# Moving a graph layer's per-edge coefficients to an earlier pass, spacing out buffer fills, and zeroing part of an accumulator on GpSimd

### What is the reference?

```python
def _L2_gnn_ref(x, bases, comps, alpha, edge_index, edge_type):
    row, col = (edge_index[0], edge_index[1])
    deg = jax.ops.segment_sum(ones, row, num_segments=n)
    deg_inv = jnp.where(deg > 0, jax.lax.rsqrt(jnp.maximum(deg, 1.0)), 0.0)
    norm = deg_inv[row] * deg_inv[col]
    h_j = x[col]
    c_e = comps[edge_type]
    hj_b = c_e[:, :, None] * h_j[:, None, :]
    msg = jnp.einsum('ebd,bdf->ef', hj_b, bases)
    msg = msg * alpha[edge_type] * norm[:, None]
    out = jax.ops.segment_sum(msg, row, num_segments=n)
    return out
...
edge_index = jnp.stack([src, dst])
x = _layernorm(x + _L0_gnn_ref(x, edge_index, L0_gnn_W, L0_gnn_b), axis=-1)
x = _layernorm(x + _L1_gnn_ref(x, edge_index, ...), axis=-1)
x = _layernorm(x + _L2_gnn_ref(x, L2_gnn_bases, L2_gnn_comps, L2_gnn_alpha, edge_index, edge_type_50), axis=-1)
x = _layernorm(x + _L3_gnn_ref(x, edge_index, edge_attr_2, ...), axis=-1)
```

### Which lines change?

It has three parts. The three coefficient operations (`edge_coefs`) move from layer 2's VectorE program to that of layer 0's pass; they read a copy of the table that is laid out once by base and then type (`comps_t`), so that the product reads contiguously, and ScalarE's queue stores each group's four coefficients over fields 4 to 7 of the same records in `rec_by_src`, which layer 2 loads anyway. The padding stores of `rows_by_dst` after the first each wait for two more rounds of four scatter groups. And 12,600 of the 25,600 columns of layer 2's accumulator are zeroed by GpSimd after layer 1's gathers, the other 13,000 by VectorE as before.

```diff
--- before.py
+++ after.py
@@ -104,10 +104,13 @@
         rel_flat = region[:, at:at + BUCKETS * BASES * FEAT]
         rel_acc = rel_flat.rearrange("p (t f) -> p t f", f=BASES * FEAT)
         at += BUCKETS * ROW
-
+        late = at + BUCKETS * FEAT
+        rel_late = region[:, BUCKETS * FEAT:late]
+        rel_ahead = region[:, late:LAYERS]
+
+        comps_t = region[:, LAYERS:LAYERS + BASES * RELS].rearrange("p (b r) -> p b r", b=BASES)
         rows8 = region[:, at:at + WAVE * GROUP * ROW].rearrange("p (r u k) -> p r u k", r=WAVE, u=GROUP)[:, :, :, 0:XROW]
-        kind_at = LAYERS
-        assert kind_at + GROUP * RELS * (1 + BASES) <= max(NAT + FILL_CHUNKS * XROW, LAYERS)
+        kind_at = at + WAVE * GROUP * ROW
         kind_hot = region[:, kind_at:kind_at + GROUP * RELS].rearrange("p (u r) -> p u r", u=GROUP)
         kind_at += GROUP * RELS
         kind_coef = region[:, kind_at:kind_at + GROUP * BASES * RELS].rearrange("p (u b r) -> p u b r", u=GROUP, b=BASES)
@@ -131,7 +134,7 @@
         pos_f = sb("pos_f", [P, KEYS, RING * GROUP])
         pos_i = sb("pos_i", [P, KEYS, RING * GROUP], I32)
         pos_row = sb("pos_row", [P, KEYS, RING * GROUP], I32)
-        coefs = sb("coefs", [P, RING, GROUP, BASES])
+        coefs = sb("coefs", [P, 2, GROUP, BASES])
         deg_part = sb("deg_part", [P, 2, PAIRS_OF_GROUP])
         ones16 = sb("ones16", [P, P], BF16)
         upper16 = sb("upper16", [P, P], BF16)
@@ -202,6 +205,7 @@
         PAD_S_COLS = RING * GROUP * P // SREC
         S_FILLS = -(-CHUNKS // PAD_S_COLS)
         ROW_FILLS = -(-CHUNKS // FILL_CHUNKS)
+        FILL_PACE = NAT_GROUPS // RING * 4 // 5 // ROW_FILLS
         ROWS_LOADED = 10
         WLOADS = 10 + ROWS_LOADED + RING * GROUP
         NAT_ROUNDS = [-(-(NAT_GROUPS - q) // RING) for q in range(RING)]
@@ -230,6 +234,7 @@
         s_keys = sem("keys_loaded")
         s_kinds = sem("kinds_loaded")
         s_wload = sem("weights_loaded")
+        s_relz = sem("relation_sums_zeroed")
         s_x = sem("x_loaded")
         s_xpad = sem("x_pad_rows_zeroed")
         s_seen = sem("vector_seen")
@@ -248,6 +253,7 @@
         s_key_done = sem("key_totals_raised")
         s_block = sem("position_steps")
         s_coef = sem("coef_steps")
+        s_cstored = [sem(f"coefs_stored{h}") for h in range(2)]
         s_prefix_in = sem("prefix_in")
         s_prefix_out = sem("prefix_out")
         s_attr = sem("attr_summed")
@@ -408,6 +414,7 @@
         n3b = NodeLoop(n3a)
         s_bn_in = sem("bn_in")
         s_bn_out = sem("bn_out")
+        presets += [(s, 16) for s in s_cstored]
         s_tables = sem("tables_ready")
         s_stored = sem("tables_stored")
         s_mu_in = sem("mu_in")
@@ -543,6 +550,8 @@
             sp.wait_ge(s_tables, 2)
             sp.dma_start(y_table[0:PAD_NODE, :].rearrange("(t p) f -> p t f", p=P), ln_tmp).then_inc(s_stored, 16)
             sp.wait_ge(s_stored, 48)
+            for h in range(2):
+                sp.wait_ge(s_cstored[h], 16 * (GROUPS // 2) + 16)
             stage_records(p2, stS, recS_view)
             sp.wait_ge(s_tables, 3)
             sp.dma_start(q_table[0:PAD_NODE, :].rearrange("(t p) f -> p t f", p=P),
@@ -643,6 +652,7 @@
                         gather(i, q)
 
             gather_rows(p1a, stD, xp_table, ROW)
+            pool.memset(rel_ahead, 0.0).then_inc(s_relz, 1)
             gather_rows(p2, stS, y_table, FEAT)
 
             def gather_q(i, r):
@@ -685,6 +695,9 @@
             act.wait_ge(s_tmpl, 4)
             for c0 in range(0, CHUNKS, FILL_CHUNKS):
                 c1 = min(CHUNKS, c0 + FILL_CHUNKS)
+                if c0:
+
+                    act.wait_ge(s_nscat[0], 64 * (c0 // FILL_CHUNKS * FILL_PACE))
                 act.dma_start(rows_dram[0:P * CHUNKS, :].rearrange("(p c) k -> p (c k)", p=P)[:, c0 * XROW:c1 * XROW],
                               fill_flat[:, 0:(c1 - c0) * XROW]).then_inc(s_rfill, 16)
 
@@ -754,7 +767,11 @@
                 act.activation(G[:, q, :, 0:FEAT], banks[q % 2].rearrange("p (u f) -> p u f", u=GROUP), ACT.Copy
                                ).then_inc(s_rows, 1)
 
-            pipeline(act, [(turn_back, 1), (take_rows, 0)])
+            def store_coefs(i, q):
+                act.wait_ge(s_coef, 12 * i + (3 * q + 3))
+                act.dma_start(recS_dram.rearrange("(p c) k -> p c k", p=P)[:, ds(16 * i + 4 * q, 4), SREC - BASES:SREC],
+                              coefs[:, q % 2]).then_inc(s_cstored[q % 2], 16)
+            pipeline(act, [(turn_back, 1), (take_rows, 0), (store_coefs, 0)])
             feed(n0, [X, acc])
             take_root(TILES)
             feed(n1a, [X])
@@ -779,13 +796,12 @@
 
             def scale_hot(i, q):
                 act.wait_ge(p2.hot, when(i, q, 1))
-                act.wait_ge(s_coef, 12 * i + (3 * q + 3))
                 for u in range(GROUP):
 
                     act.wait_ge(p2.used, 16 * i + (4 * q + u + 5))
                     for b in range(BASES - 1):
                         ins = act.activation(wide[:, u, b, :], hot[:, q, u, :], ACT.Copy,
-                                             scale=coefs[:, q, u, b:b + 1])
+                                             scale=stS[:, q, u, 4 + b:5 + b])
                     ins.then_inc(p2.scaled, 1)
             pipeline(act, [(scale_hot, 0)])
             feed(n2, [rel_acc[:, :, b * P:(b + 1) * P] for b in range(BASES)], turn=False)
@@ -1198,7 +1214,6 @@
             then(dve.memset(G[:, :, :, FEAT:FEAT + 1], 1.0))
 
             dve.wait_ge(s_wload, 16 * WLOADS)
-            then(dve.tensor_tensor(comps, comps, alpha.unsqueeze(2).to_broadcast([P, RELS, BASES]), ALU.mult))
             then(dve.tensor_scalar(sign_row, rows["gamma3"], 0.0, 2.0, ALU.is_ge, ALU.mult))
             then(dve.tensor_scalar(sign_row, sign_row, -1.0, None, ALU.add))
             then(dve.tensor_tensor(size_row, rows["gamma3"], sign_row, ALU.mult))
@@ -1219,6 +1234,9 @@
             dve.wait_ge(s_prefix_out, 3)
             then(dve.tensor_scalar(attr_mean, banks[3][:, 0:2], 1.0 / E, None, ALU.mult))
             dve.wait_ge(s_fill, 16 * S_FILLS)
+            dve.wait_ge(s_rfill, 16 * ROW_FILLS)
+            then(dve.tensor_tensor(comps_t, comps.rearrange("p r b -> p b r"),
+                                   alpha.unsqueeze(1).to_broadcast([P, BASES, RELS]), ALU.mult))
             dve.wait_ge(s_maps, 32)
 
             iota4 = iota.unsqueeze(1).to_broadcast([P, GROUP, P])
@@ -1259,16 +1277,18 @@
                                 ).then_inc(s_payload, 1)
 
             def edge_coefs(i, q):
+                dve.wait_ge(s_staged[q], p0.staged(i))
                 dve.tensor_tensor(kind_hot, iota[:, 0:RELS].unsqueeze(1).to_broadcast([P, GROUP, RELS]),
                                   stS[:, q, :, KIND:KIND + 1].to_broadcast([P, GROUP, RELS]), ALU.is_equal
                                   ).then_inc(s_coef, 1)
                 shape = [P, GROUP, BASES, RELS]
                 dve.wait_ge(s_coef, 12 * i + (3 * q + 1))
                 dve.tensor_tensor(kind_coef, kind_hot.unsqueeze(2).to_broadcast(shape),
-                                  comps.rearrange("p r b -> p b r").unsqueeze(1).to_broadcast(shape), ALU.mult
+                                  comps_t.unsqueeze(1).to_broadcast(shape), ALU.mult
                                   ).then_inc(s_coef, 1)
                 dve.wait_ge(s_coef, 12 * i + (3 * q + 2))
-                dve.tensor_reduce(coefs[:, q], kind_coef, AX_X, ALU.add).then_inc(s_coef, 1)
+                dve.wait_ge(s_cstored[q % 2], 32 * i + (16 * (q // 2) + 16))
+                dve.tensor_reduce(coefs[:, q % 2], kind_coef, AX_X, ALU.add).then_inc(s_coef, 1)
 
             def add_degrees(i, q):
                 tiles = load_tiles(mapS, i, q)
@@ -1280,7 +1300,7 @@
                     dve.wait_ge(s_degadd, 8 * i + (2 * q + j + 2))
                     to = degs[:, ds(tiles[j], 1), 0:1]
                     dve.tensor_tensor(to, to, deg_part[:, q % 2, j:j + 1].unsqueeze(1), ALU.add).then_inc(s_degadd, 1)
-            pipeline(dve, [(hot_of(p0, stS, free_when_turned(p0)), 2), (copy_payload, 1),
+            pipeline(dve, [(hot_of(p0, stS, free_when_turned(p0)), 2), (edge_coefs, 1), (copy_payload, 1),
                            (add_degrees, 0)])
             dve.wait_ge(s_degadd, 2 * GROUPS + 2)
             then(dve.memset(acc_flat, 0.0))
@@ -1470,7 +1490,8 @@
             then(dve.tensor_tensor(ln_tmp, Xt, over_rows(dinv), ALU.mult))
             dve.sem_inc(s_tables, 1)
             dve.wait_ge(s_stored, 48)
-            then(dve.memset(rel_flat, 0.0))
+            dve.wait_ge(s_relz, 1)
+            then(dve.memset(rel_late, 0.0))
 
             def add_relations(i, q):
                 tiles = load_tiles(mapS, i, q)
@@ -1483,14 +1504,13 @@
 
                 dve.wait_ge(p2.hot, when(i, q, 1))
                 dve.wait_ge(p2.used, 16 * i + (4 * q + 4))
-                dve.wait_ge(s_coef, 12 * i + (3 * q + 3))
```

(4 more changed lines are left out.)

### What does the profiler show before the change?

The page is one execution under the profiler, slowest core; times in us unless marked ns, Lnnn a source line. Parts: engine busy times, 40 slices in busy tenths (PEclk is TensorE's granted clock), DMA queues, the critical chain, the costliest instruction groups (busy, mean ns, idle before and its releaser), DMA issues. The chain is left out here.

```text
span 14972.9 us, 239987 instructions
## 1 busy us (share of the span) xinstructions
PE 9329.5 (62%) x54568; PEld 7106.7 (47%) x54569; DVE 8766.1 (59%) x22591; ACT 3417.1 (23%) x9097; POOL 8502.9 (57%) x8473
## 2 busy tenths in 40 slices
PE   4660003555556768888878875777777677777665
PEld 2330002444445557777767763444444444444454
DVE  7771002333336767777767768999999422222598
ACT  2000001222220021111112223666666322222000
POOL 2777777777771047777710004777777477777200
PEclk7665555555559989999999997999998999999997
DMA  8000001111116634444454431111123233333553
GB/s 331 19 7 16 7 7 40 56 56 56 56 56 154 160 71 108 108 108 108 108 82 90 91 73 38 49 49 49 49 49 46 64 106 105 105 105 105 120 148 95
DMA packets 1531990, 1216.28 MB, mean 81 GB/s; under 512 B 840374, under 2 KB 1223724, under 8 KB 1527340
## 3 DMA queue, kind: packets, MB, share of 16 engines
q0 software_dynamic: 270720, 462.07, 13.4%
q1 hardware_dynamic: 1131836, 407.74, 12.3%
q10 hardware_dynamic: 129392, 345.99, 6.1%
HBM read 723.23 MB, written 484.31 MB: 81 GB/s over the span
## 5 line engine op out<-in xcount | busy, mean ns | idle before, releaser
L636 POOL DMA_INDIRECT gathered<-y_table,staged_src x1712 | 1929.3, 1127 | 2069.1 <-DMA staged_src<-rec_by_src 1546.0
L636 POOL DMA_INDIRECT gathered<-xp_table,staged_dst x1712 | 1643.9, 960 | 1405.5 <-issue 1284.0
L655 POOL DMA_INDIRECT gathered<-q_table,staged_rounds x1712 | 1679.6, 981 | 715.9 <-issue 601.2
L607 POOL DMA_INDIRECT rec_by_src<-staged_nat x1612 | 1589.9, 986 | 757.5 <-issue 472.0
L1231 DVE TENSOR_TENSOR hot<-iota,staged_src 128x512 bf16<-128x512 f32 (+1 forms) x856 | 589.6, 689 | 2401.6 <-DMA staged_src<-rec_by_src 2401.6
L617 POOL DMA_INDIRECT rows_by_dst<-gathered,staged_src x1712 | 1652.2, 965 | 532.8 <-issue 473.6
L988 PE MATMUL bank<-wide,gathered 128*128 128x384 f32 x3424 | 1470.5, 557 | 737.8 <-DVE sq L1487 611.1
L953 PE MATMUL bank<-ident,gathered 128*128 128x128 f32 x13696 | 1654.9, 280 | 427.0 <-DMA gathered<-xp_table,staged_dst 417.2
L953 PEld LDWEIGHTS bank<-ident,gathered 128*128 128x128 f32 x13696 | 1576.3, 192 | 496.0 <-issue 435.8
L787 ACT ACTIVATE wide<-hot,coefs 128x128 f32<-128x128 f32 x5136 | 1548.6, 387 | 958.3 <-DVE coefs L1271 898.3
L1374 DVE CUSTOM_DVE_ANT_0 wide<-bank,hotT 128x256 f32<-128x256 f32 x3424 | 1248.1, 421 | 588.5 <-PE bank L953 348.9
(11 more groups left out here) (270 smaller groups left out, 17060.1 us busy)
## 6 DMA issues: line engine op xcount, KB each, us to landing
xp_edges<-gathered ACTq DMA_DIRECT2D x428, 264.0 KB
gathered<-xp_edges SPq DMA_DIRECT2D x428, 264.0 KB, 2.8
region<-rows_by_dst SPq DMA_DIRECT2D x428, 262.0 KB, 3.1
rows_by_dst<-region ACTq DMA_DIRECT2D x28, 3930.0 KB, 97.0
hidden<-wide ACTq DMA_DIRECT2D x428, 256.0 KB, 2.1
wide<-hidden SPq DMA_DIRECT2D x216, 256.0 KB, 2.8
gathered<-hidden SPq DMA_DIRECT2D x212, 256.0 KB, 3.1
rows_by_dst<-gathered,staged_src POOLq DMA_INDIRECT x1712, 2.3
```

What stands on the lines that cost most here:

```text
L607: pool.indirect_dma_start(out=recS_dram, out_offset=offset(stN[:, q, u, SREC:NREC].bitcast(I32)), in_=stN[:, q, u, 0:SREC], in_offset=None ...
L636: pool.indirect_dma_start(out=G[:, q, u, 0:width], out_offset=None, in_=table, in_offset=offset(st[:, q, u, 0:1].bitcast(I32))).then_inc(s ...
L655: pool.indirect_dma_start(out=G[:, q, u, 0:FEAT], out_offset=None, in_=q_table, in_offset=offset(stM[:, h, q, u, 0:1].bitcast(I32))).then_ ...
```

### What were the times without the change?

| | |
|---|---|
| time, median of 3 runs | 15015.61 us (15011.18 to 15020.14) |
| the profiled execution: its own time, its span | 14974.65 us, 14972.9 us |
| busy: TensorE, VectorE, GpSimd, ScalarE | 62%, 59%, 57%, 23% |
| layer 0's pass, 2500 to 3000 us, busy: TensorE, VectorE, GpSimd | 262.6, 176.1, 379.7 of 500 us, granted clock 0.50 |
| layer 2's pass, 10000 to 11000 us, busy: TensorE, VectorE, GpSimd, ScalarE | 745.4, 956.5, 787.3, 631.5 of 1000 us, granted clock 0.90 |

### Faster or slower?

The edit hardly moved the run time (+0.21%).

The changed kernel takes 15044.61 us (15022.46 to 15063.05), the kernel before 15015.13 us (15007.56 to 15020.14), 17 runs each: a ratio of 1.0021, 95% interval 1.0013 to 1.0028. It is slower by 0.2%, and the forecast was 2.3% faster.

What follows compares the result with a forecast made beforehand. VectorE was taken to bound layer 2's pass, with GpSimd's four gathers the next limit. 15015 - 290 (layer 2) - 95 (fills) + 45 (moved work) = 14,675 us, range 14,570 to 14,800.

Steps and rivals of the forecast that it cites:

- layer 2's pass saves 290 us: Layer 2: without coefficient operations, VectorE's 5.75 us a group falls to GpSimd's 5.08, some 280 us, plus about 10 from zeroing.
- the spread fills give back 95: Record scatter's start: row fills' traffic delays staging loads by 116 us; spread out, fills hide and some 95 us return.
- the price of the moved work: Layer 0's pass: moved operations nearly fill VectorE's slack and rows reach GpSimd later, charged 0.1 us a group, 45 us.
- 2.9 us of idle time a group: Layer 0's pass: VectorE idles 735.3 us in 256 groups, taken as room for 2.35 us of added work a group.
- the strongest way to the other side: Layer 0: moved operations stretch scatters and ring of four to 6.1 us a group, +430, near 15,060 us; slower 0.05.
- the gathers' 1127 ns to shorten to about 960: Layer 2: gathers' mean of 1127 ns against 964 should shorten once the strided multiply, 1619 ns, is gone.
- The shorter zeroing: Layer 2: VectorE zeroes 13,000 of 25,600 accumulator columns, saving about 10 of 21.4 us.

### Why was the prediction wrong?

The prediction had three terms: layer 2's pass saves 290 us, the spread fills give back 95, and the moved work costs 45 in layer 0's pass; 14,675 us in all, range 14,570 to 14,800. The kernel takes 15,045 us.

**The step that failed is the price of the moved work.** It was put at 0.1 us a group, because VectorE had 2.9 us of idle time a group for 2.35 us of added work. The pass went from 5.08 to 5.96 us a group, and 2175 us became 2546: +371 us and not +45. The course named as the strongest way to the other side, the ring of four stretched past its slack to 6.1 us a group and 15,060 us, is nearly what came, and it was thought the unlikely one. Its cause was another one, though: it named the moved operations, and where they stand alone, without their stores, they cost 0.07 us a group.

**The main cause of the outcome is a part of the change that the sum left out: the stores of the coefficients, 512 packets of 16 bytes a group.** The changed kernel took 1.0021 of the time of the kernel before. With the stores left out it took 0.9795, 5.14 us a group in layer 0's pass, although the three operations stood where the change puts them. With the same bytes stored as 128 contiguous pieces of 64, to a table of their own, it took 0.9806, 5.17 us a group: against 1.0021 that is 2.15%, some 320 us. (Layer 2 does not use the stored coefficients in these two runs; the load that a table of their own would need was not tried.) So the price lies in how they are laid in memory and not in ScalarE's issue or in waiting for them. With 16-byte stores at the same stride into another table the kernel took 0.9896: 1.25% came back by leaving the records' memory, and 0.9% only with larger packets.

**Small stores slow a pass that moves the same rows through latency.** GpSimd's scatters of one group must land before the next records are loaded into their buffer. The time from the last scatter's end to the one-hot of those records rose from 3.45 to 6.18 us: the scatter lands 1.2 us later, the load takes 0.8 us longer, and VectorE, in over a third of the groups still at earlier work just before, starts 0.7 us later. Without stores the whole was 3.39 us, with contiguous ones 3.40. The load is slow where it is issued close behind a store of 16-byte pieces, 3.49 us against 1.85. With the pieces in another table such loads still took 2.86 us against 1.74, but only 48 of 339 met a store, and not 172 of 337. So the 1.25% is what another place for the stores gave back, and not shown to be a price of sharing memory; why fewer loads meet a store there was not settled. The Trainium skill's page "DMA: Bandwidth & Descriptors", section "Why small descriptors are slow (HBM only)", says that a DMA engine's internal bus spends a fixed overhead on each packet; the runs agree in direction, a packet taking an engine about 8 ns with 16 bytes and 10 ns with 64. That time is too small to be the delay itself: some 530 packets on 16 engines are about 0.3 us of each engine a group, by an estimate from these numbers, while a store of 8 KB landed 3.5 us after its issue in 16-byte packets and 1.6 us after in 64-byte ones. Where the rest of the delay arises no run shows.

**The idle time of VectorE was the wrong measure of the room.** Before, GpSimd's own work set the pace of the pass. Behind it stood a loop over three groups, from the release of a buffer to its next release, and its slack was about 1.7 us in all three (2.54 us from a group's rows to their scatter, of which about 0.8 remain even when GpSimd waits for them), not 2.9 us in each. The later landings of scatters and loads alone, 2.0 us, are more than that. After it every further delay counts, and that is why two other parts of the change also have a price, though they cost little when the stores are gone: with the product and the reduction moved behind the degree sum that ScalarE waits for, the kernel took 0.9864, and with the coefficient table in PSUM, so that the product has one SBUF operand, 0.988; both together, with the stores as the change has them, 0.9824.

**The hold-up of GpSimd is not a matter of the stride, and it moved along with the product.** The prediction expected the gathers' 1127 ns to shorten to about 960 once the strided product, 1619 ns, was gone from their pass, and it charged the scatters of layer 0's pass nothing for the product that came there. The contiguous product is shorter, 995 ns, but a scatter that begins during it is held up in the same way. The timelines (start us, us, engine, line, operation), first of layer 2 before, then of layer 0 after:

```profile
10500.31 1.63 DVE L1267 TENSOR_TENSOR region<-region,comps 128x800 f32<-128x800 f32 x1
...
10501.12 1.65 POOL L636 DMA_INDIRECT gathered<-y_table,staged_src  x1 [0.30 <-issue]
```

```profile
3003.22 0.59 ACT L767 ACTIVATE gathered<-bank 128x512 f32<-128x512 f32 x1
...
3004.47 0.99 DVE L1286 TENSOR_TENSOR region<-region 128x800 f32<-128x800 f32 x1
3004.62 1.67 POOL L626 DMA_INDIRECT rows_by_dst<-gathered,staged_src  x1 [2.96 <-ACT gathered L767]
...
3006.60 0.95 POOL L626 DMA_INDIRECT rows_by_dst<-gathered,staged_src  x1 [0.30 <-DVE gathered L1276]
```

In both the GpSimd instruction ends 0.83 us after the VectorE one, and takes 1.65 or 1.67 us where the others take 0.95. The scatter at 3004.62 also shows the loop at its end: GpSimd had idled 2.96 us for ScalarE's rows. With the table in PSUM the scatters' mean fell from 1042 to 984 ns with a product of the same length: the 282 scatters that began during it took 957 ns on average, against 1298 ns for the 294 in the changed kernel. The Trainium skill's page "SBUF — State Buffer", section "Who interferes with whom", says of the port pair that GpSimd and VectorE share that it is an exclusive lock, and that a VectorE instruction with two SBUF inputs contends with a GpSimd instruction that reads SBUF; the two timelines and the run with the table in PSUM agree with it.

**Layer 2 gave 219 us, not 290.** The mechanism was right: the coefficient operations left the pass, VectorE began to wait and GpSimd's gathers became the limit. The size was off because their pace was taken as 5.08 us a group and is 5.27: a gather's descriptors take 1003 ns, not 964. VectorE's scaling of the last base, with two SBUF inputs, still stands in that pass, and the 374 gathers that began during it took 1193 ns on average, the others 950. The shorter zeroing is as forecast, 21.4 to 10.9 us.

**The fills gave 108 us, close to the 95 forecast.** The first record scatter starts 11 us earlier and the scatter is 97 us shorter; the waits for staged records beyond the first fell from 116 to 2.8 us in the first 300 us. No run spread the fills alone.

So -108 and -219 stand against +371, which is +44 us; the medians differ by +30, and the rest lies in the other passes and in the spread of single executions, where these runs show no cause.

### What carries over to other kernels?

When work is moved into a pass because an engine idles there, do not measure the room by that engine's idle share: follow the loop from a buffer's release back to its release, add up its parts, and see how much of the turn is slack. Count every transfer that the move brings with it, by packets and not by bytes alone, and ask which landings in that loop they can delay. Here 8 KB a group cost next to nothing as 64-byte pieces in a table of their own; as 16-byte pieces they cost 0.3 us a group there and 0.8 in the records. Several removals that each bring back most of the same loss can be a sign of an exhausted loop and not of several independent costs.

### What did the hardware show that was not expected?

- A queue of small stores lengthened the landing of others: the last scatter of a group landed 1.34 us after its instruction's end before, 1.33 with 64-byte stores, and 2.56 in the changed kernel, with 16-byte stores that took 4.4% of the engines' time.
- A load of records issued within 2.5 us behind such a store took 3.49 us and the others 1.85; with the stores going to another table 2.86 and 1.74, and with 64-byte stores 1.82 and 1.84.
- The product of 128 x 800 elements took 1619 ns in layer 2's pass with its table read at a stride and 995 ns in layer 0's with the table contiguous. An indirect DMA caught in it ended 0.83 us after it in both. With one operand in PSUM, 987 ns, it held up none of the 282 that began during it.
